# A mixture-of-experts first layer with its contraction of 192 split as 128 + 64, the 64-row parts paired on the array's halves, one tile ahead of the second layer

### What does this kernel compute?

```python
def _L0_ffn_ref(x, W1, b1, W2, b2, Wr1, br1, Wr2, br2):
    E, K, D = 8, 2, 192              # F = 4 * D = 768 hidden channels
    h = jax.nn.relu(jnp.einsum('bsd,hd->bsh', x, Wr1) + br1)
    score = jnp.einsum('bsd,ed->bse', h, Wr2) + br2
    _, idx = jax.lax.top_k(score, K)
    mask = (jax.nn.one_hot(idx, E) > 0).any(axis=-2)
    w = jax.nn.softmax(jnp.where(mask, score, -jnp.inf), axis=-1)
    out = jnp.zeros_like(x)
    for e in range(E):
        mid = jax.nn.relu(jnp.einsum('bsd,fd->bsf', x, W1[e]) + b1[e])
        ye = jnp.einsum('bsf,df->bsd', mid, W2[e]) + b2[e]
        out = out + w[..., e:e + 1] * ye
    return out
```

### What was edited?

The first layer contracts 128 + 64 rows where it contracted 96 + 96. The 64-row weights of hidden blocks f and f+3 lie on partitions 0 to 63 and 64 to 127 of the same columns, and the last third of each normalised row is stored twice, so that a gathered row has 256 columns and its turned form has that third on both halves of the partitions. TensorE now runs the first layer of tile t, turns the rows of t+1, and then runs the second layer of t-1. The copies of the two layers' weights have semaphores of their own, and ScalarE waits for the whole first layer.

```diff
@@ -56,7 +56,8 @@
 
 ETILES = (2 * TOK + NE * (ST - 1)) // ST
 BODIES, REST = ETILES // UN, ETILES % UN
-EW1, EW2 = 2 * FF, FM * D + FM
+KH = D - 128
+EW1, EW2 = FF + FF // 2, FM * D + FM
 ER = 1 + 2 * TOK
 QT = NT // 4
 IDB = 64
...
@@ -177,12 +178,13 @@
             .rearrange("p w (n t) -> p w n t", t=ETILES)
 
         home = work[:, 0:NE * (EW1 + EW2 + D)].rearrange("p (e f) -> p e f", e=NE)
-        w1 = [item_buf(i, 0)(2, FF) for i in (SZ, DU)]
+        w1 = [item_buf(i, 0)(EW1) for i in (SZ, DU)]
         w2 = [item_buf(i, 0)(EW2 + D) for i in (DELTA, US)]
         mid = item_buf(SZ, 1)(2, FM, ST)
         piece = item_buf(DU, 1)
-        xg, ye = piece(UN, D), piece(UN, D)
-        xgT = item_buf(DELTA, 1)(2, 2, ST)
+        xg = piece(UN, D + KH)
+        piece = item_buf(DELTA, 1)
+        xgT, ye = piece(2, 2, ST), piece(UN, D)
         piece = cutter(work[:, :], 4 * 2 * QT * D)
         yq = [piece(2, QT, D) for _ in range(4)]
 
...
@@ -194,7 +196,7 @@
 
         scratch = nc.dram_tensor("bc_rows", (2 * NG, GB, 2 * NS, L), F32, kind="Internal").ap()
 
-        xr = nc.dram_tensor("normalised", (1 + TOK, D), F32, kind="Internal").ap()
+        xr = nc.dram_tensor("normalised", (1 + TOK, D + KH), F32, kind="Internal").ap()
 
         ys = nc.dram_tensor("expert_outputs", (ER + ETILES * ST, D), F32, kind="Internal").ap()
 
...
@@ -337,12 +339,17 @@
             def store_xa(j0, j1):
 
                 for p0, p1 in PARTS:
-                    sp.dma_start(xr[1:1 + TOK, :].rearrange("(j p) d -> p j d", p=TP)[p0:p1, j0:j1],
-                                 xa_part[j0 // 8][p0:p1, j0 % 8:j0 % 8 + j1 - j0]).then_inc(xa_st, 16)
+                    to = xr[1:1 + TOK, :].rearrange("(j p) d -> p j d", p=TP)[p0:p1, j0:j1]
+                    rows = xa_part[j0 // 8][p0:p1, j0 % 8:j0 % 8 + j1 - j0]
+                    sp.dma_start(to[:, :, 0:D], rows).then_inc(xa_st, 16)
+                    with nc.allow_non_contiguous_dma(reason="the last third of a row twice"):
+                        sp.dma_start(to[:, :, D:D + KH], rows[:, :, 128:D]).then_inc(xa_st, 16)
 
             def load_home(e):
 
-                sp.dma_start(home[0:KD, e, 0:EW1].rearrange("p (c f) -> p c f", c=2), a["W1T"][e].rearrange("(c p) f -> p c f", p=KD)).then_inc(ld_home, 16)
+                sp.dma_start(home[:, e, 0:FF], a["W1T"][e, 0:128, :]).then_inc(ld_home, 16)
+                for r in range(2):
+                    sp.dma_start(home[KH * r:KH * (r + 1), e, FF:EW1], a["W1T"][e, 128:D, FF // 2 * r:FF // 2 * (r + 1)]).then_inc(ld_home, 16)
                 sp.dma_start(home[:, e, EW1:EW1 + EW2], a["W2b1"][e]).then_inc(ld_home, 16)
                 sp.dma_start(home[:, e, EW1 + EW2:], a["b2"][e].partition_broadcast(128)).then_inc(ld_home, 16)
 
...
@@ -605,12 +613,13 @@
 
 
             def relu_tile(t, s):
-                for bank, fs in ((0, range(0, FM // 2)), (1, range(FM // 2, FM))):
-                    act.wait_ge(m_mm, 2 * t + bank + 1)
-                    for f in fs:
-                        last = nc.scalar.activation(mid[:, s % 2, f, :], pair[s % 2][:, bank, ST * (f - fs[0]):ST * (f - fs[0] + 1)], ACT.Relu,
-                                                    bias=w2[s % 2][:, FM * D + f:FM * D + f + 1])
-                    last.then_inc(m_act, 1)
+                act.wait_ge(m_mm, t + 1)
+                act.wait_ge(w2_rdy, t + 1)
+                for f in range(FM):
+                    bank, o = f // (FM // 2), ST * (f % (FM // 2))
+                    last = nc.scalar.activation(mid[:, s % 2, f, :], pair[s % 2][:, bank, o:o + ST], ACT.Relu,
+                                                bias=w2[s % 2][:, FM * D + f:FM * D + f + 1])
+                last.then_inc(m_act, 1)
 
             with act.Fori(0, BODIES) as i:
                 for s in range(UN):
...
@@ -937,15 +946,12 @@
             def turn_rows(i, s):
                 pe.wait_ge(ld_x[s], 16 * (i + 1))
                 for c in range(2):
-                    last = nc.tensor.transpose(px[0:KD, s % 2, ST * c:ST * (c + 1)], xg[:, s, KD * c:KD * (c + 1)], ident[:, :])
+                    last = nc.tensor.transpose(px[:, s % 2, ST * c:ST * (c + 1)], xg[:, s, 128 * c:128 * (c + 1)], ident[:, :])
                 last.then_inc(xg_tr, 1)
 
             def second_layer(t, s):
+                pe.wait_ge(m_act, t + 1)
                 for f in range(FM):
-                    if f == 0:
-                        pe.wait_ge(m_act, 2 * t + 1)
-                    if f == FM // 2:
-                        pe.wait_ge(m_act, 2 * t + 2)
                     last = nc.tensor.matmul(px[:, 2 + s % 2, 0:D], mid[:, s % 2, f, :], w2[s % 2][:, D * f:D * (f + 1)],
                                             start=(f == 0), stop=(f == FM - 1))
                 last.then_inc(e_mm, 1)
...
@@ -953,23 +959,31 @@
             def first_layer(t, s):
                 pe.wait_ge(xg_cp, t + 1)
                 pe.wait_ge(w_rdy, t + 1)
-                for f in range(FM):
-                    for c in range(2):
-                        last = nc.tensor.matmul(pair[s % 2][:, 2 * f // FM, ST * (f % (FM // 2)):ST * (f % (FM // 2) + 1)],
-                                                w1[s % 2][0:KD, c, 128 * f:128 * (f + 1)], xgT[0:KD, s % 2, c, :],
-                                                start=(c == 0), stop=(c == 1))
-                    if f in (FM // 2 - 1, FM - 1):
-                        last.then_inc(m_mm, 1)
+                half = FM // 2
+                for q in range(half):
+                    to = lambda r: pair[s % 2][:, r, ST * q:ST * (q + 1)]
+                    for r in range(2):
+                        f = q + half * r
+                        nc.tensor.matmul(to(r), w1[s % 2][:, 128 * f:128 * (f + 1)], xgT[:, s % 2, 0, :], start=True, stop=False)
+                    for r in range(2):
+                        rows = slice(KH * r, KH * (r + 1))
+                        last = nc.tensor.matmul(to(r), w1[s % 2][rows, FF + 128 * q:FF + 128 * (q + 1)], xgT[rows, s % 2, 1, :],
+                                                start=False, stop=True)
+                last.then_inc(m_mm, 1)
 
             def tiles(i, first, count=UN):
                 for s in range(count):
                     t = i * UN + s
-                    turn_rows(i, s)
+                    if not (first and s < 2):
+                        need(pe, m_act, t - 1)
+                    first_layer(t, s)
+                    if count == UN or s + 1 < count:
+                        turn_rows(i if s + 1 < UN else i + 1, (s + 1) % UN)
                     if not (first and s == 0):
                         need(pe, ye_cp, t - 2)
                         second_layer(t - 1, (s - 1) % UN)
-                    first_layer(t, s)
-
+
+            turn_rows(0, 0)
             tiles(0, True)
             with pe.Fori(1, BODIES) as i:
                 tiles(i, False)
...
@@ -1325,18 +1339,24 @@
                     else:
                         last.then_inc(share_rdy, 1)
 
-            def fetch(t, s):
-
-                need(dve, ye_cp, t - 1)
+            def fetch_first(t, s):
+
+                need(dve, m_mm, t - 1)
                 apart(dve)
                 e = dve.value_load(texp_i[0:1, bass.ds(t, 1)], min_val=0, max_val=NE - 1)
-                nc.vector.tensor_copy(w1[s % 2][0:KD].rearrange("p c f -> p (c f)"),
-                                      home[0:KD, bass.ds(e, 1), 0:EW1].rearrange("p o f -> p (o f)"))
-                nc.vector.tensor_copy(w2[s % 2], home[:, bass.ds(e, 1), EW1:].rearrange("p o f -> p (o f)")).then_inc(w_rdy, 1)
+                nc.vector.tensor_copy(w1[s % 2], home[:, bass.ds(e, 1), 0:EW1].rearrange("p o f -> p (o f)")).then_inc(w_rdy, 1)
+                return e
+
+            def fetch_second(t, s, e):
+
+                need(dve, ye_cp, t - 1)
+                need(dve, m_act, t - 1)
+                nc.vector.tensor_copy(w2[s % 2], home[:, bass.ds(e, 1), EW1:].rearrange("p o f -> p (o f)")).then_inc(w2_rdy, 1)
 
             def copy_rows(t, s):
                 dve.wait_ge(xg_tr, t + 1)
-                nc.vector.tensor_copy(xgT[0:KD, s % 2], px[0:KD, s % 2, 0:2 * ST].rearrange("p (c n) -> p c n", c=2)).then_inc(xg_cp, 1)
+                need(dve, m_mm, t - 1)
+                nc.vector.tensor_copy(xgT[:, s % 2], px[:, s % 2, 0:2 * ST].rearrange("p (c n) -> p c n", c=2)).then_inc(xg_cp, 1)
 
             def copy_out(i, t, s, first):
                 dve.wait_ge(e_mm, t + 1)
...
@@ -1346,17 +1366,23 @@
 
             def tiles(i, first, count=UN):
                 for s in range(count):
-                    copy_rows(i * UN + s, s)
+                    t = i * UN + s
+                    more = count == UN or s + 1 < count
+                    if more:
+                        e = fetch_first(t + 1, (s + 1) % UN)
+                        copy_rows(t + 1, (s + 1) % UN)
                     if s > 0:
-                        copy_out(i, i * UN + s - 1, s - 1, first)
```

(24 more changed lines are left out.)

### Where does the old version spend its time?

The page is one execution under the profiler, slowest core; times in us unless marked ns, Lnnn a source line. Parts: engine busy times, 40 slices in busy tenths (PEclk is TensorE's granted clock), DMA queues, the critical chain, the costliest instruction groups (busy, mean ns, idle before and its releaser), DMA issues.

```text
span 1283.6 us, 18395 instructions
## 1 busy us (share of the span) xinstructions
PE 1024.4 (80%) x6422; PEld 922.1 (72%) x6422; DVE 1015.3 (79%) x879; ACT 773.5 (60%) x2101; POOL 556.5 (43%) x275
## 2 busy tenths in 40 slices
PE   3867887997987888889698888856687369999990
PEld 3745776877777787777677778656677269999990
DVE  1775999899989989979998997999875655445444
ACT  0366897778689687777968868865561113333332
POOL 0002554355544445445554454553442245565640
PEclk9866989987998998899899889888799579999995
DMA  7130232222322223322232221232324411111116
GB/s 203 42 147 0 73 135 85 73 75 77 124 84 81 73 73 111 111 73 76 72 103 91 100 73 73 91 128 74 120 85 126 128 25 41 40 40 40 40 37 166
DMA packets 38733, 109.33 MB, mean 85 GB/s; under 512 B 7420, under 2 KB 25379, under 8 KB 30467
## 3 DMA queue, kind: packets, MB, share of 16 engines
q1 hardware_dynamic: 30752, 97.16, 23.1%
q0 software_dynamic: 4128, 8.46, 2.4%
q10 hardware_dynamic: 3779, 2.74, 0.9%
HBM read 99.29 MB, written 8.27 MB: 84 GB/s over the span
## 4 chain that ended last, share of the span: by engine, by line
PE 34%; issue 23%; DVE 19%; POOL 14%; ACT 5%; ACTq 2%; DMA 2%; SPq 0%; DVEq 0%; POOLq 0%
POOL work L1418 14%; DVE work L1107 9%; PE px L949 7%; PE px L758 6%; DVE px L1094 5%; PE pg L958 5%; PE px L958 4%; PE pg L670 3%; PE pg L705 2%; ACTq L404 2%; ACT work L500 2%; PE pg L785 1%; DMA work<-expert_outputs 1%; PE px L940 1%; PE pg L795 1%
## 5 line engine op out<-in xcount | busy, mean ns | idle before, releaser
L1418 POOL TENSOR_TENSOR work<-work 128x1974 f32<-128x1974 f32 x96 | 419.7, 4372 | 555.1 <-DVE work L1113 555.1
L758 PE MATMUL px<-work,ident 128*128 128x141 f32 x3072 | 441.5, 307 | 64.4 <-POOL work L1418 64.4
L1107 DVE TENSOR_TENSOR_SCAN work<-work,px 128x2256 f32<-128x2256 f32 x96 | 465.4, 4848 | 34.4 <-ACT work L500 28.5
L500 ACT ACTIVATE work<-acts,negA 128x140 f32<-128x140 f32 x1536 | 473.0, 399 | 17.7 <-DVE work L1107 17.4
L758 PEld LDWEIGHTS px<-work,ident 128*128 128x128 f32 x3072 | 431.2, 212 | 69.9 <-issue 69.9
L1094 DVE TENSOR_TENSOR px<-acts,work 128x2256 f32<-128x2256 f32 x96 | 241.2, 2513 | 3.1
L670 PE MATMUL pg<-xT,work 96*128 (+1 forms) x368 | 107.1, 438 | 27.3 <-ACT acts L457 13.2
L670 PEld LDWEIGHTS pg<-xT,work 96*128 96x128 f32 x368 | 72.2, 206 | 52.7 <-issue 36.5
L611 ACT ACTIVATE acts<-pg,acts 128x128 f32<-128x128 f32 x132 | 38.8, 365 | 103.5 <-PE pg L958 103.5
L949 PE MATMUL px<-acts 128*128 128x192 f32 x516 | 93.0, 330 | 0.0
L949 PEld LDWEIGHTS px<-acts 128*128 128x128 f32 x516 | 81.6, 190 | 3.2 <-ACT acts L611 0.3
(11 more groups left out here) (166 smaller groups left out, 1018.3 us busy)
## 6 DMA issues: line engine op xcount, KB each, us to landing
work<-bc_rows SPq DMA_DIRECT2D x64, 1128.0 KB, 8.4
work<-in_W2b SPq DMA_DIRECT2D x8, 579.0 KB, 10.4
work<-in_W1T SPq DMA_DIRECT2D x8, 576.0 KB, 9.9
work<-in_patches SPq DMA_DIRECT2D x1, 2304.0 KB, 16.9
work<-expert_outputs SPq DMA_DIRECT2D x4, 360.0 KB
work<-expert_outputs ACTq DMA_DIRECT2D x4, 360.0 KB
out<-h SPq DMA_DIRECT2D x4, 360.0 KB
normalised<-acts SPq DMA_DIRECT2D x2, 480.0 KB
```

The source lines that it names most:

```text
L500: last = nc.scalar.activation(rows[:, n, t0:t1], delta[:, s, m, b * L + t0:b * L + t1], ACT.Exp, scale=negA[:, d, m, n:n + 1])
L758: last = nc.tensor.matmul(dst, ident[:, :], X[:, k % 3, n * L:(n + 1) * L], start=False, stop=(n == NS - 1), skip_group_check=True)
L1107: nc.vector.tensor_tensor_scan(x, dec, add, 0.0, ALU.mult, ALU.add).then_inc(scan_d, 1)
L1418: nc.gpsimd.tensor_tensor(x, x, bc[:, b % 2, 1, 0:CM * L], ALU.mult).then_inc(hc_pool, 1)
```

### How long did it take before?

| | |
|---|---|
| time, median of 3 runs | 1281.33 us (1280.33 to 1283.54) |
| profiled execution: its time, its span | 1285.37 us, 1283.6 us |
| TensorE busy in the span | 1024.4 us (80%) |
| VectorE, ScalarE, GpSimd busy | 1015.3, 773.5, 556.5 us |
| 1090 to 1240 us: TensorE busy, granted clock | 30.00 of every 30 us, 1.00 |
| the same stretch, of every 30 us: VectorE, ScalarE, GpSimd busy | 14.6 to 15.0, 10.6 to 10.9, 17.6 to 18.3 us |
| the chain that ended last, span: TensorE, VectorE, GpSimd, issue | 34%, 19%, 14%, 23% |

### What happened to the run time?

Slower: a run takes 1.7% more time than it did.

| | before | changed |
|---|---|---|
| time, median of 4 runs | 1282.43 us (1280.33 to 1283.8) | 1306.26 us (1305.13 to 1306.99) |
| ratio on record, 95% interval | | 1.0173 [1.0155, 1.0191] |
| span of the profiled execution | 1283.6 us | 1304.2 us |
| one tile of the expert loop, steady | 4.89 us | 5.31 us |
| first turn to the end of the last second layer | 1038.65 to 1253.04: 214.4 us | 1036.69 to 1274.04: 237.4 us |

By the ratio on record the change makes the kernel 1.7% slower; the two medians of the table lie 23.8 us, or 1.9%, apart. The expert loop alone accounts for it: 23.0 us more in the profiled executions. What lies ahead of the loop and behind it did not get longer.

The account below looks back on a forecast made before the run. TensorE paces the expert loop at 4.89 us a tile; with it quicker, the loop over the gather was taken as the limit at 4.64 us. Saving 0.25 us x 41 tiles = 10 us gave 1271 us, between 1262 and 1287.

Parts of the forecast that it names:

- The step that failed: Expert loop on TensorE: overlap of halves and cost of six alternations a tile unknown, so about half of 0.67 us expected.
- the saving of 0.67 us: First layer: twelve 64-row records, side by side on two halves, cost what six did, 6 x 0.112 us less a tile.
- The named way to slower: Expert loop: halves do not overlap, each alternation costs 0.05 us; 4.89 + 0.30 us a tile, 1293 us; slower given 0.20.
- The loop over the gather: Expert loop: second layer's end to gather, landing, second layer two tiles later, 9.28 us or 4.64 us a tile.
- The start, taken as nothing: Start of the expert loop: claimed to change by nothing, like its last tiles and the wider stores and gathers.

### Why was the prediction wrong?

The forecast was 1271 us, 10 us faster. The changed kernel took 1306.26 us against 1282.43 us, a ratio of 1.0173 [1.0155, 1.0191].

**The main cause.** TensorE sets the pace of the expert loop, and the changed first layer alternates between 128-row and 64-row products six times for each tile. Each alternation costs 0.195 us: with all 128-row products of a tile put first and all 64-row ones behind them, two alternations instead of six (and the scatters a tile later, so that nothing else held TensorE up), a tile took 4.53 us instead of 5.31 us, and the kernel 1270.38 us instead of 1306.26 us. Six alternations are 1.17 us a tile against 0.67 us that the pairing saves; the measured tile is 0.42 us longer than before, 18.1 us over 43 tiles. In the trace of the changed kernel the first product after a 128-row block starts 0.20 us behind the last one instead of 0.11, and the block's first weight load, which otherwise runs 0.10 us ahead of its product, starts only then. The Trainium skill has this on its page "TensorEngine Tiling (Array Packing)", Tiling Modes, Key Properties: changing the tiling mode, and not just the tile, "drains the TensorE". This trace agrees: the step there is 0.20 us where it is 0.11 us inside a block.

**The step that failed.** The prediction counted the six alternations a tile, said that its rows show neither what one costs nor whether the halves overlap, and halved the saving of 0.67 us for both unknowns together, without a reason for the half. As the halves do overlap, that left 0.33 us a tile for the alternations, or 0.055 us each. The runs show 0.195 us each, 3.5 times as much. That one term turns the sum of TensorE's tile round: 4.89 - 0.67 + 0.33 = 4.55 us was meant, 4.89 - 0.67 + 1.17 = 5.39 us comes out, and 5.31 us was measured. The last 0.08 us are two small things in the same trace: the second layer took 1.95 instead of 1.99 us, and the last alternation of a tile, into the turning of rows, added 0.05 us there (0.27 instead of 0.22 us) where the others add 0.10 us.

**The price stood in the trace of the kernel before,** in the scan ahead of the loop, at the same full clock. There 128-row products of 141 columns are followed in one place by 12-row products (L730) and in another by 128-row products (L705), of 282 columns both:

```profile
175.93 0.28 PE L758 MATMUL px<-work,ident 128*128 128x141 f32 x1
176.14 0.50 PE L730 MATMUL pg<-dbl,dt_w 12*128 12x282 f32 x1
176.49 0.40 PE L730 MATMUL pg<-dbl,dt_w 12*128 12x282 f32 x1
...
542.62 0.28 PE L758 MATMUL px<-work,ident 128*128 128x141 f32 x1
542.74 0.40 PE L705 MATMUL pg<-upad,diag_conv 128*128 128x282 f32 x1
542.98 0.40 PE L705 MATMUL pg<-upad,diag_conv 128*128 128x282 f32 x1
```

The change to 12 rows takes 0.21 us to the first product instead of 0.12, and 0.35 us to the second instead of 0.24: about 0.20 us in all. It is a change to 12 rows and not to 64, so it would have been an estimate, but six of them are 1.2 us a tile, more than the 0.67 us to be saved.

**What was right.** The halves do run side by side: paired records start within 0.01 us of each other, and twelve 64-row records in one block take 0.87 us, which is six times 0.112 us and one alternation. The new order by itself is neutral: alone it ran at 1286.0 us beside 1283.42 us, ratio 1.001 [0.9985, 1.0035].

**The named way to slower.** The prediction's strongest case for a slower kernel assumed that the halves do not overlap and that an alternation costs 0.05 us, and came to 1293 us. Both parts were wrong. The halves overlap, and six alternations at 0.195 us less the saving of 0.67 us come to 0.50 us a tile, more than the 0.30 us of that sum.

**The loop over the gather.** The prediction let the tile end at 4.64 us, by the loop from a tile's second layer over its scatter and the next gather back to TensorE, because a gather now has two periods from the scatter ahead of it to its rows' second layer instead of three. In the changed kernel that loop never ended last: at 5.31 us a tile TensorE did not wait in the steady stretch. It does appear once TensorE is quicker: with the products grouped and the scatters where they were, TensorE waited 10.1 us for gathers between 1060 and 1230 us, a tile took 4.85 us on the mean and the kernel 1283.36 us, a ratio to the kernel before of 0.9992 [0.9973, 1.0011]. With each scatter a tile later the wait was gone and the ratio 0.9881 [0.9851, 0.991]. So the loop was seen rightly and taken 0.2 us a tile too short. That the kernel without that loop's wait and with four of the six alternations gone comes to 1270.38 us, all but the 1271 us of the forecast, is luck: the forecast had that loop as the limit, at 4.64 us a tile, and this kernel runs without it at 4.53 us.

**The start, taken as nothing.** It cost about 4.9 us, the rest of the 23.0 us by which the loop grew in the profiled executions; some 0.5 us of it is a second wait of TensorE for turned rows, the rest goes with the clock. Between 1045 and 1055 us the changed kernel was granted 0.57 of the clock and issued 46 records, the kernel before 1.00 and 78. With the products grouped, or with the new order alone, that stretch shows 1.00 again. The kernel with grouped products differs from the changed one in the grouping alone, so the late rise goes with the six alternations in these traces. It is one trace of each kernel, and why the clock rose later is not shown.

### What carries over to other kernels?

Before pairing small contractions on parts of the array, count the changes between full and partial products and price each: here it was 0.195 us, the length of nearly two records of 0.112 us, and a place where short and full products already met in the trace showed about the same. Put all full products of a stage first and all partial ones behind them. And when a stage is made quicker or its order shifted by a tile, follow the transfers that feed it back to what they queue behind: here the gain of the grouping showed only after the scatter ahead of each gather was moved.

### What did the runs show of the hardware?

- An alternation between 128-row and 64-row float32 products of 128 columns cost 0.195 us at the full clock (2.4 GHz): 0.09 us more from the last record of a block to the first of the next, and 0.10 us more to the next one, where the block's first weight load did not run ahead of its product.
- Paired 64-row products on the two halves cost as much as one: twelve in one block took 0.87 us, alternation included. The Trainium skill's page "TensorE: Matmul & The Clock Gate", Part 3, has matmuls in different row groups run concurrently, and this trace agrees: each two start within 0.01 us.
- In the changed kernel the clock stood at its lower level, 1.2 GHz, through the first two first layers of the loop and nearly all of its first second layer, until 1053.6 us (TensorE busy 7.28 of 10 us, then 10.00 of 10 us, granted 0.50 and 0.57). The kernel before was at 2.4 GHz from 1044.6 us on.
- GpSimd's scatter took 1.53 us on the mean in the kernel before and 1.04 us in the changed one, while its small copy ahead of it grew from 0.18 to 0.80 us. In each kernel the longer one of the two ran beside VectorE's copies of weights: before, the scatter from 1156.81 beside copies from 1156.50 to 1158.25 us, and in the changed kernel the small copy from 1156.02 beside a copy from 1155.92 us. No run tried this by itself.
